# More dummy products between the attention quarters of a fused attention and spiking feed-forward kernel

**Trace summary.** The page is one execution under the profiler, slowest core; times in us unless marked ns, Lnnn a source line. Parts: engine busy times, 40 slices in busy tenths (PEclk is TensorE's granted clock), DMA queues, the critical chain, the costliest instruction groups (busy, mean ns, idle before and its releaser), DMA issues.

```text
span 260.7 us, 6284 instructions
## 1 busy us (share of the span) xinstructions
PE 236.9 (91%) x2388; PEld 220.6 (85%) x2388; DVE 191.3 (73%) x369; ACT 150.0 (58%) x294; POOL 132.6 (51%) x222
## 2 busy tenths in 40 slices
PE   6789799888787999999999999999799899999990
PEld 6789798878577899989999999899698799999980
DVE  5697779979956866679785979597869848653516
ACT  3764658438636666776677566656456455435430
POOL 6416587596784568356945495538435515030000
PEclk9999999999979999999999999999999999999997
DMA  6798228414403240333043302331100010010111
GB/s 197 218 338 213 76 81 236 114 27 141 123 23 85 80 113 14 86 81 105 20 122 84 102 24 73 94 80 46 42 2 4 2 43 0 3 41 0 44 40 40
DMA packets 22410, 21.24 MB, mean 81 GB/s; under 512 B 3046, under 2 KB 22118, under 8 KB 22374
## 3 DMA queue, kind: packets, MB, share of 16 engines
q1 hardware_dynamic: 22329, 20.82, 27.8%
q10 hardware_dynamic: 51, 0.01, 0.0%
HBM read 7.47 MB, written 2.10 MB: 37 GB/s over the span
## 4 chain that ended last, share of the span: by engine, by line
PE 69%; DVE 16%; DMA 5%; SPq 3%; ACT 3%; issue 3%; DVEq 0%; ACTq 0%
PE p_y L941 18%; PE p_mm L830 5%; PE p_g L830 5%; PE p_g L831 5%; PE p_g L832 5%; PE p_mm L831 5%; PE p_mm L832 5%; PE p_s L873 4%; PE p_st L902 4%; DVE row_max L716 3%; PE p_t L839 2%; DVE qk_rest L758 2%; SPq L348 2%; PE p_o L1052 2%; DMA Q<-parts 2%
## 5 line engine op out<-in xcount | busy, mean ns | idle before, releaser
L941 PE MATMUL p_y<-w_proj_raw,h_act 128*128 128x256 f32 x240 | 58.8, 384 | 0.0
L423 POOL TENSOR_TENSOR prob<-prob 128x512 f16<-128x512 f32 x32 | 37.0, 1155 | 40.2 <-ACT prob L503 40.2
L716 DVE TENSOR_REDUCE row_max<-p_s 128x4 f32<-128x512 f32 x52 | 35.6, 684 | 29.7 <-PE p_s L873 27.6
L941 PEld LDWEIGHTS p_y<-w_proj_raw,h_act 128*128 128x128 f32 x240 | 43.2, 190 | 4.6
L503 ACT ACTIVATE prob<-p_st 128x512 f32<-128x512 f32 x64 | 38.1, 596 | 14.0 <-PE p_st L902 9.8
L830 PE MATMUL p_g<-x_hi,w_fc_hi 128*128 128x256 f32 x128 | 39.3, 307 | 0.0
L831 PE MATMUL p_g<-x_lo,w_fc_hi 128*128 128x256 f32 x128 | 36.1, 282 | 0.0
L832 PE MATMUL p_g<-x_hi,w_fc_lo 128*128 128x256 f32 x128 | 36.1, 282 | 0.0
L543 ACT ACTIVATE h_act<-p_g 128x512 f32<-128x512 f32 x32 | 19.1, 596 | 29.1 <-PE p_g L832 29.1
L787 DVE TENSOR_TENSOR prob<-prob 128x512 f16<-128x512 f32 x32 | 27.6, 863 | 0.0
L830 PEld LDWEIGHTS p_g<-x_hi,w_fc_hi 128*128 128x128 f32 x128 | 24.3, 190 | 0.3
(11 more groups left out here) (132 smaller groups left out, 624.2 us busy)
## 6 DMA issues: line engine op xcount, KB each, us to landing
K<-parts SPq DMA_DIRECT2D x42, 128.0 KB, 2.5
Q<-parts SPq DMA_DIRECT2D x42, 128.0 KB, 2.4
ctx_raw<-ctx_t SPq DMA_DIRECT2D x8, 256.0 KB, 2.6
out<-X SPq DMA_DIRECT2D x7, 256.0 KB, 2.1
X<-x SPq DMA_DIRECT2D x1, 1024.0 KB, 8.3
w_fc_raw<-wfc_t SPq DMA_DIRECT2D x1, 1024.0 KB, 11.3
w_proj_raw<-wproj_t SPq DMA_DIRECT2D x1, 1024.0 KB, 7.5
X<-x SPq DMA_DIRECT2D x2, 256.0 KB, 3.8
```

Of the source, the lines that this page charges most:

```text
L423: nc.gpsimd.tensor_tensor(prob_lo[:, i % PB, :], prob[:, i % PB, :], prob_hi[:, i % PB, :], ALU.subtract).then_inc(plo_pool_done, 1)
L716: nc.vector.tensor_reduce(row_max[:, n % 3, HQ * q:HQ * (q + 1)], scores(i), AX.X, ALU.max).then_inc(max_done, 1)
L941: return nc.tensor.matmul(y_bank(g, k), h_act[:, buf, j, S * k:S * (k + 1)], W_raw["proj"][:, 2 * i + j, :], start=2 * i + j == 0 and (k = ...
```

**Starting point.**

| what | value |
|---|---|
| time, median of 2 runs | 262.56 us (261.26 to 263.87) |
| the profiled execution's own time | 262.53 us |
| its span | 260.7 us |
| PE busy | 236.9 us, 91% of the span |
| DVE (VectorE) busy | 191.3 us, 73% |
| ACT (ScalarE) busy | 150.0 us, 58% |
| POOL (GpSimd) busy | 132.6 us, 51% |
| chain that ended last | PE 69%, DVE 16%, DMA 5% of the span |
| dummy products of the quarters | 96, between 30.6 and 77.3 us |
| granted TensorE clock, mean | 0.987 of full speed |

**Computes.**

```python
# x, ctx: (16, 128, 256)
xn = layernorm(x)
Q, K, V = heads(xn @ w_q.T + b_q), heads(ctx @ w_k.T + b_k), heads(ctx @ w_v.T + b_v)
attn = softmax(Q @ K.T / 4)                       # per batch and head, 128 x 128
x = x + (attn @ V) @ w_o.T + b_o                  # heads put side by side first
xn2 = layernorm(x)
y = square(relu(xn2 @ W_fc.T)) @ W_proj.T
mem, count = 0, 0
for _ in range(5):                                # beta 0.9, threshold 1
    mem = 0.9 * mem + y - (mem > 1)
    count += mem > 1
x = x + count / 5
```

**Modification.** Three edits to PE's program. At the end of each of the quarters 0 to 17 (in the quarters with u % 4 == 1, in which a transpose follows late, at the old place ahead of the scores and products with V) PE now makes dummy products: 12 where the quarter has a Q, K, V or output projection or the transposes of a normalised input, 24 where it has none. By the offsets in the code that is 11 quarters with 12 and 7 with 24: 300 in place of 96. And 32 more are made once, ahead of the wait for the first rows `m_rows`.

```diff
-    WARM_UP, WARM = 56, 8
+    WARM_UP, WARM, WARM_LIGHT, WARM_ROWS = 56, 12, 24, 32
...
+            def keep_warm(u):
+
+                loaded = any(lead_at(u, t, lead) is not None for t, lead in zip((*T_QK, T_V, T_XT), (*LEAD_QK, LEAD_V, LEAD_XT)))
+                loaded = loaded or batch_at(u, T_OP) is not None
+                warm(WARM if loaded else WARM_LIGHT)
+
             def scores_step(u):
...
                     n, q = divmod(i, NQ)
                     g, k = divmod(n, GB)
+                    if i == 0:
+                        warm(WARM_ROWS)
                     if q == 0:
                         pe.wait_ge(mrow_in, 16 * (n + 1))
...
-                g = quarter_at(u, T_S1)
-                g = None if g is None else g // GQ
-                if g and u < T_G[0] and not any(group_at(u, t) is not None for t in (*T_QK, T_V)):
-                    warm(WARM)
+                if 0 <= u < T_G[0] and u % NQ == 1:
+                    keep_warm(u)
                 if not T_AHEAD <= u < T_G[0]:
                     scores_step(u)
...
                     t_reader = (mcopy_done, n + 1)
+                if 0 <= u < T_G[0] and u % NQ != 1:
+                    keep_warm(u)
```

**Outcome.** Change in run time: +2.6%.

The changed kernel took 269.13 us (median of 11 runs, 267.80 to 270.78), the kernel before, timed beside it, 261.59 us (median of 10, 261.23 to 263.87). The ratio is 1.0265, 95% interval 1.023 to 1.03: slower, and 0.3 us above the upper end of the range predicted.

A forecast was written before the change was run, and what follows sets the result against it. After quarter 18 TensorE was taken to bound the kernel, so the filling quarters' lateness counts; no single engine paces those. 0.2 + 4.4 - 1.7 = +2.9 us, taken as 2.4, gave 265.0 us, range 260.8 to 268.8.

The forecast's parts named there:

- The price of a dummy: Each dummy takes 0.0525 us of TensorE time; the 236 added make 12.4 us, against 8.7 us of idle TensorE.
- The 32 ahead of the first rows fall into that wait: Ahead of the first rows, the 32 dummies (1.7 us) fall into the 1.5 us wait and cost about 0.2.
- About half of the dummies in the quarters are absorbed, those where TensorE leads are paid: In the quarters, dummies fall mostly into 3.4 and 1.4 us of waits; where TensorE leads, 84 are paid, 4.4 us.
- The clock gives 1.7 us back: Behind the stack of Q: with its 1.9 us wait filled, the clock should stay up, saving 1.7 us.
- The way to be clearly slower: Waits move along with TensorE instead of filling; 12.4 - 1.7 us paid, 273.3 us; slower by over 2%: chance 0.15.

**Why the prediction was wrong.**

The main cause of the slower time is the dummies of the quarters 0 to 13. They lie in TensorE's program ahead of the transposition of the row maxima in quarter 13, from which the row transfer, the last stack of Q and then the feed-forward stage follow. With them left out alone the kernel was 0.67% slower than before instead of 2.65%, so 5.2 of some 7 us are theirs.

The forecast added up +2.9 us; by the start of the feed-forward stage the trace has +6.47. Step by step:

- **The price of a dummy** (0.0525 us, 236 more of them, 12.4 us) held: 24 took 1.26 us, 32 took 1.68.
- **The 32 ahead of the first rows fall into that wait**: held. In two runs that kept them, with other dummies left out or moved, TensorE still waited 0.6 and 0.8 us for the rows behind them. Leaving them out alone gained nothing (1.0319, interval 1.0257 to 1.0381, against 1.0265).
- **About half of the dummies in the quarters are absorbed, those where TensorE leads are paid**: right in kind, 0.7 us too small. Up to quarter 13 the code makes 156 more, 8.2 us. From the first rows to that transposition TensorE had 3.54 us idle, and now has none; 4.05 us came out as delay, where the forecast had paid 64 of them, 3.4 us. The 120 that it put at nothing are 6.3 us, the waits that were to hold them 4.8, and 1.9 of these lie behind the transposition, where an early dummy can't fill them.
- **The clock gives 1.7 us back**: this is the step that failed most. The forecast took the wait for the last stack (1.9 us) as filled, so that the clock would stay up behind it. But what this wait is for starts from TensorE's own transposition and moved with it: the transposition came 4.70 us later, and the wait grew from 1.85 to 2.58 us. The granted clock fell again (0.50, then 0.90 of full speed, against 0.56 and 0.59 before). From the stack to the first feed-forward product the forecast had 20 x 0.0525 - 1.7 = -0.65 us, the trace has +0.81. The size of the term was about right: with 48 further dummies in that wait the clock stayed at 1.00 and the stretch was 1.3 us shorter than in the changed kernel, which was still 2.2% slower with them (1.0219): the clock is not the main cause. The mechanism exists; the change doesn't set it off.
- **Not in the sum at all**: between the transposition and the landing of the stack 0.96 us were added, as one of SyncE's issues of that stack's DMAs took 1.55 us instead of 0.60. And the first score product behind the first rows came 0.65 us later, 0.2 of it forecast; 0.47 us of this lie ahead of the first dummy, in the transposition of the first row maxima (25.38 us before, 25.85 after). The change has nothing there: it is how the two profiled executions differ, and four runs with parts of the change have 25.39 to 25.41.
- **The way to be clearly slower** that the forecast named, that the waits move along with TensorE, has the right mechanism, but as if nothing were filled: 273.3 us. The wait for the last stack moved; the 3.54 us of idle time ahead of the transposition were filled.

Against the sum the trace has 1.46 us more for the clock, 0.96 for the slow issue, 0.69 for the early dummies and 0.45 up to the first rows: 3.56 together.

That the dummies' place costs time was excluded: the old 96 at the end of the quarter took 0.9991 of the time before (0.9952 to 1.0029).

What stays open: how the 0.67% of the remaining part divides. The 20 more dummies behind the stack are about 1.0 us by their price and the slow issue 0.72 us in that run's trace, but there the clock stayed up and gave some of it back: the first feed-forward product came 0.69 us later than before.

**What to carry to other kernels.**

Before a wait is taken as room to fill, follow it back: if what it waits for starts from the same engine, work put ahead of that start moves the wait and doesn't fill it. Idle time ahead of the start held 3.5 us of dummies here, and those beyond it were paid in full; behind it, 48 dummies filled the whole wait, cost nothing that shows and kept the clock. So dummy work for the clock belongs right ahead of the wait itself, in the number that the wait holds, and its worth (1.3 us here) is to be set against every dummy elsewhere. No run here puts them in that wait alone, without the others.

**What was not expected of the hardware.**

A slow stack of DMAs went together with an instruction load. PE's dummies lengthen its program (5248 instructions in place of 4776, weight loads counted), and the instruction queue q8 moved 21 packets instead of 19, one to 250 instructions in both. Here is the DMA view of the changed kernel from 73.7 to 75.3 us, the time of the slow issue (packets, MB, share of 16 engines):

```profile
q1 hardware_dynamic: 277, 0.25, 58.5%
q8 instruction: 1, 0.02, 3.7%
```

In each of the six profiles of kernels with more dummies than before (104 to 380 in place of 96), one issue of the last stack of Q took 1.32 to 2.15 us, and one packet of that queue began within that issue or less than 0.1 us ahead of it. In the kernel before and with the old 96 at the end of the quarter, whose issues took about 0.60, none began while that stack was issued or in flight (a packet of the other instruction queue, q14, did in both, behind the last issue). With the 32 dummies ahead of the first rows left out, TensorE's program is shorter by as many products ahead of that point: the load moved from 73.9 to 75.3 us, and the slow issue from the fourth (1.55 us) to the last (1.84 us). In the kernel before, an issue at 173.6 us took 1.25 us with such a packet 0.06 us ahead of it, but one at 164.0 us took 1.08 us with none near. That the load is the reason is argued from this, not isolated. The Trainium skill ("Runtime: NRT & Kernel Launch", section "Instruction fetch mechanics") says that instruction memory is refilled in blocks of 16 KiB through the sequencer's own DMA queue, and that the cost of such a boundary is mostly hidden. The packets of 0.02 MB fit the first. The second is said of the engine that fetches; here it was issues of another engine, SyncE, that took 0.7 to 1.6 us longer.

The clock is not settled by the length of the wait alone. TensorE stood idle for the last stack for 1.85 us before, for 1.9 us with the old 96 at the end of the quarter and for 1.8 us with the early dummies left out. Behind it the granted clock was 0.56 and 0.59 over 4 us in the first, 0.50, the lower level of 1.2 GHz, over 6 us in the second, and 1.00 in the third. Executions of one kernel differ as well: with the early dummies left out the mean over the whole was 0.978 to 0.997 in ten of them.
